# Experts of a decoder layer: row gathers issued ahead of scale gathers, the first expert's weights split before its rows, gelu's table loaded at the start, the last scatters issued tile by tile

## The chip, the cores and the metric

One core of a Trainium2 chip runs the whole program. The metric is the device time of one execution in microseconds. Three runs of the kernel before are shown, and one more execution with a profile.

## The reference

A decoder layer over 64 sequences of 128 tokens of 256 features: causal self-attention with rotary positions (16 heads), a layer norm; cross-attention both ways with a second input and a gate, a layer norm; a mixture of 16 experts with expert choice, a layer norm. Only the experts matter here. Each expert takes the 512 tokens with its highest logits, so a token may have none, one or several experts:

```
xn = xf / rms * norm_weight
logits = xn @ router_weight.T + router_bias
probs = softmax(logits)
idx = top_k(logits.T, 512)
h = gelu(xn[idx] @ fc1[e].T + fc1_bias)
y = (h @ fc2[e].T + fc2_bias) * probs[idx, e]
output[idx] += y
output /= gate_sums where a token is assigned
```

All of it is in float32.

## The kernel before

The program has four stages, each a block of its own with a barrier behind it: attention, the choice of tokens, the experts (`run_experts`, L1765), and the last layer norm (`finish`, L2035). The attention stage leaves in DRAM, for each token, a row of 272 numbers (256 normalised features and the 16 probabilities, `normed_rows`) and the residual rows (`x_rows`). The choice stage leaves one scale for each token (one over its gate sum) in DRAM and, in SBUF, the table `slot_rows` with the 512 row numbers of each expert as 128 partitions by 4.

`run_experts` does 16 experts one after the other, in pairs of two buffers: pair 0 is written out, the others run in a hardware loop on each engine. Every float32 matrix product is made of three passes over a rounded high part and the remaining low part of both operands (`PASSES`), so each operand is split in two. For one expert:

- SP loads the 1 MB of fc1 weights (L1834), the 1 MB of fc2 weights (L1836), and the biases (L1839, L1840). Each load waits until the split of the expert before has used the raw buffer, of which there is one for each matrix: fc1's for DVE's subtraction, fc2's for POOL's.
- POOL (GpSimd) gathers. It copies the expert's 4 columns of row numbers, and for each of the 4 columns issues an indirect DMA of 128 rows (L1868) and one of the 128 scales (L1870). Both count on one semaphore, `gathered`. The gathers are issued one expert ahead. Then it subtracts to get the low part of fc2's weights (L1893), and then scatters the y tiles of the expert before with 4 indirect DMAs that add to the residual rows in DRAM (L1884); each batch of four scatters waits for all four y tiles (`y_ready`). Small adds on one number (`hold`, L1853) carry the waits.
- PE transposes the rows (L1919, 8 matmuls), then does fc2 of the expert before (L1949, 96 matmuls, in 4 token tiles), then fc1 of this one (L1932, 48 matmuls, in 8 groups of 6 that use two PSUM banks in turn).
- ScalarE copies the transposed rows as high part (`xeT`, L1973), then makes the high parts of both weights (L1978, L1980), then gelu of the 8 fc1 groups (L1986, two buffers of `h_full`). It waits for both weight loads at once.
- DVE makes the gates, row probability times scale (L2009), the low part of the rows (L2012), the first y tile of the expert before (L2000, L2002), the low part of fc1's weights (L2019), the other y tiles, and then a cast and a subtraction for each gelu group (L2028, L2030).

The order on each engine is written out by hand in these functions; no scheduler moves anything. The waits that tie the engines are:

```
need(pe, gathered[k], 2 * 16 * QT * (i + 1))      # transposes: rows and scales
need(pe, gelu_ready, u - 1)                       # fc1: a bank is free again
need(act, h_ready, u - 1)                         # gelu: h_full is free again
need(pool, w_high, 2 * e + 2)                     # POOL's subtraction
need(pool, y_ready, QT * (e + 1))                 # scatters
```

The whole text of the functions that the diff touches:

## Time and profile before

| | us |
|---|---|
| median of 3 runs | 1821.99 |
| lowest and highest run | 1818.09, 1823.34 |
| profiled execution, its own time | 1816.95 |
| its span, first to last instruction | 1814.9 |
| attention and choice of tokens, to | 1313.5 |
| experts, from and to | 1314.0, 1764.9 |
| last layer norm, from and to | 1764.9, 1814.9 |

Over the span PE is busy 86%, DVE 78%, POOL 59% and ScalarE 53%. In the expert stage, 451 us long, POOL's share is above 80%. Times of the trace are counted from the start of the span. A row of the time line gives the start, the duration, engine, source line, operation, what it writes and reads, the shape, and in brackets the idle time of the engine before it with what ended it.

### The profile page before, as it was taken

Reading aid. Unit: us, or ns where it says so; the run is one execution under the profiler, and the core shown is the slowest. Engines: PE = TensorE matmul, PEld = TensorE weight load, DVE = VectorE, ACT = ScalarE, POOL = GpSimd, SP = SyncE. Lnnn points to the kernel's source line nnn. Section 1 sums busy time; section 2 is a strip of 40 time slices with the busy share of each in tenths; the row PEclk is TensorE's granted clock in tenths of the full one; section 3 lists DMA queues with packets and bytes.
Section 4 is the critical chain, followed back from the end, with each engine's and each line's share of the span. In section 5 each row is a group of like instructions: output and inputs, shape, how many; then the busy total and the mean of one; then the engine's idle time right before and its main releaser. Section 6 shows DMA issues by size and latency. Waiting matters only on the chain. (4 is left out here: it accounts for less than half of the span.)

```text
span 1814.9 us, 42582 instructions
## 1 busy us (share of the span) xinstructions
PE 1554.8 (86%) x12826; PEld 1390.8 (77%) x12826; DVE 1416.1 (78%) x3454; ACT 956.0 (53%) x2609; POOL 1072.0 (59%) x1467
## 2 busy tenths in 40 slices
PE   5899999999999999999999999634469989999950
PEld 4888988888888888888888888533458878778840
DVE  4578888888888888888888887568758777877835
ACT  2567666666665766666666666300334434433417
POOL 4556656756666665675666663300078888888733
PEclk8899999999999999999999999978779999999975
DMA  5334443443433334343343342010045444454428
GB/s 183 115 103 114 118 120 108 117 120 95 129 114 104 119 117 113 108 117 123 95 131 112 100 119 73 31 31 0 7 158 136 124 133 120 115 139 112 111 45 349
DMA packets 152994, 203.22 MB, mean 112 GB/s; under 512 B 27937, under 2 KB 130209, under 8 KB 147185
## 3 DMA queue, kind: packets, MB, share of 16 engines
q1 hardware_dynamic: 136880, 176.88, 31.3%
q0 software_dynamic: 14336, 17.35, 5.6%
q10 hardware_dynamic: 1728, 8.39, 1.1%
q8 instruction: 24, 0.39, 0.1%
q14 instruction: 26, 0.21, 0.0%
HBM read 134.28 MB, written 68.26 MB: 112 GB/s over the span
## 5 line engine op out<-in xcount | busy, mean ns | idle before, releaser
L937 ACT ACTIVATE probs_a<-bank,nmax 128x128 f32<-128x128 f32 x1024 | 297.7, 400 | 14.4 <-DVE nmax L1167 11.5
L1932 PE MATMUL cbank<-xeT,w 128*128 128x512 f32 x768 | 194.7, 411 | 33.4 <-ACT h_full L1986 27.9
L1986 ACT ACTIVATE h_full<-cbank,b 128x512 f32<-128x512 f32 x128 | 88.0, 688 | 236.3 <-PE cbank L1932 176.7
L1932 PEld LDWEIGHTS cbank<-xeT,w 128*128 128x128 f32 x768 | 148.6, 197 | 74.6 <-ACT h_full L1986 34.5
L1949 PE MATMUL cbank<-w,h 128*128 128x256 f32 x1536 | 183.0, 279 | 0.6 <-DVE h L2030 0.6
L1949 PEld LDWEIGHTS cbank<-w,h 128*128 128x128 f32 x1536 | 179.8, 188 | 1.9 <-DVE h L2030 1.0
L1167 DVE TENSOR_REDUCE nmax<-bank 128x4 f32<-128x512 f32 x256 | 174.6, 682 | 7.3 <-PE bank L626 5.8
L641 PE MATMUL bank<-ident,probs_a 128*128 128x128 f32 x1024 | 154.5, 274 | 0.8 <-ACT probs_T L947 0.7
L626 PE MATMUL bank<-kstack,qstack 128*128 128x256 f32 x512 | 151.2, 377 | 0.0
L641 PEld LDWEIGHTS bank<-ident,probs_a 128*128 128x128 f32 x1024 | 123.0, 142 | 13.6 <-ACT probs_T L947 1.2
L1884 POOL DMA_INDIRECT x_rows<-y,scatter_rows x64 | 106.7, 1667 | 18.2 <-issue 18.2
L2028 DVE CAST h<-h_full 128x512 fp32r<-128x512 f32 x128 | 88.9, 694 | 36.3 <-ACT h_full L1986 35.8
L568 PE MATMUL bank<-wqk,xT 128*128 128x512 f32 x384 | 106.0, 413 | 12.0 <-DVE wv L1135 9.8
L278 POOL TENSOR_TENSOR pool_pad<-eps_col 1x1 f32<-1x1 f32 x128 | 29.5, 231 | 133.8 <-DMA cT_raw<-in_cT 133.4
L626 PEld LDWEIGHTS bank<-kstack,qstack 128*128 128x128 f32 x512 | 98.2, 192 | 9.7
L568 PE MATMUL bank<-wg,mixedT 128*128 128x256 f32 x768 | 103.7, 283 | 2.3 <-DVE mixedT L1279 2.3
L568 PEld LDWEIGHTS bank<-wg,mixedT 128*128 128x128 f32 x768 | 95.7, 188 | 3.6 <-DVE mixedT L1279 3.1
L622 PE MATMUL bank<-mask,ident_bf 128*128 128x512 bf16 x256 | 97.8, 382 | 0.4 <-DMA kstack<-qk_halves 0.3
L462 POOL TENSOR_TENSOR by_cos<-qkb,rope_cos 128x512 f32<-128x512 f32 x64 | 81.5, 1274 | 25.6 <-DVE qkb L1143 25.6
L504 POOL TENSOR_TENSOR rstd<-mv,eps_col 128x1 f32<-128x1 f32 x64 | 12.2, 191 | 137.8 <-DVE mv L1211 137.8
L2030 DVE TENSOR_TENSOR h<-h_full,h 128x512 fp32r<-128x512 f32 x128 | 88.9, 694 | 4.4
L1176 DVE COPY probs_T<-bank 128x512 f32<-128x512 f32 x128 | 87.0, 680 | 5.2 <-PE bank L641 5.2
(258 smaller groups left out, 4431.4 us busy)
## 6 DMA issues: line engine op xcount, KB each, us to landing
qk_halves<-qkT SPq DMA_DIRECT2D x64, 512.0 KB, 2.8
w_raw<-in_w SPq DMA_DIRECT2D x32, 1024.0 KB
qstack<-qk_halves SPq DMA_DIRECT2D x192, 128.0 KB, 2.9
kstack<-qk_halves SPq DMA_DIRECT2D x384, 64.0 KB, 2.9
normed_rows<-row SPq DMA_DIRECT2D x64, 136.0 KB, 1.9
xT_raw<-in_xT SPq DMA_DIRECT2D x64, 128.0 KB, 2.4
xb<-in_x SPq DMA_DIRECT2D x32, 256.0 KB, 2.7
cT_raw<-in_cT SPq DMA_DIRECT2D x32, 256.0 KB, 3.3
```

The lines of the kernel that those rows point to most:

```text
L568: last = pe.matmul(out, stationary(a, c), moving(b, c), start=(k == 0 and c == 0), stop=(k == len(PASSES) - 1 and c == chunks - 1))
L622: pe.matmul(bank[t % 2][:], ident_bf[:], mask[:].rearrange("p h k -> p (h k)"), start=True, stop=False)
L626: last = pe.matmul(bank[t % 2][:, k * 2 * T:(k + 1) * 2 * T], qstack[:, j, tile, :], kstack[:, j, :, tile, :], start=False, stop=(k == 1))
L641: last = pe.transpose(bank[2][:, h * T:(h + 1) * T], probs_a[:, t, h], ident[:])
L937: last = act.activation(probs_a[:, t, h], bank[t % 2][:, h * T:(h + 1) * T], ACT.Exp, bias=nmax[:, UNITS * j + t, h:h + 1])
L1167: dve.tensor_reduce(out=nmax[:, UNITS * j + t], in_=bank[t % 2][:].rearrange("p (h k) -> p h k", h=HU), axis=AX_X, op=ALU.max, negate=True ...
L1884: pool.indirect_dma_start(sum_all, bass.IndirectOffsetOnAxis(ap=scatter_rows[:, k, q:q + 1], axis=0), y[:, k, q], None, compute_op=ALU.add ...
L1932: last = pe.matmul(bank[m % 2][:], w1[:, k, a, c, m * P:(m + 1) * P], xeT[:, b, c, :], start=(s == 0 and c == 0), stop=(s == 2 and c == DC ...
L1949: last = pe.matmul(bank[5 + q % 2][:, 0:D], h[:, k, a, m, q * P:(q + 1) * P], w2[:, k, b, m, :], start=(s == 0 and m == 0), stop=(s == 2 a ...
L1986: act.activation(h_full[:, m % 2], bank[m % 2][:], ACT.Gelu, bias=b1[:, k, m:m + 1]).then_inc(gelu_ready, 1)
L2028: dve.tensor_copy(h[:, k, 0, m], h_full[:, m % 2]).then_inc(h_high, 1)
L2030: dve.tensor_tensor(h[:, k, 1, m], h_full[:, m % 2], h[:, k, 0, m].bitcast(F32), ALU.subtract).then_inc(h_ready, 1)
```

## The change

In `run_experts`, four edits. (1) `gather` issues the four row gathers first and then the four scale gathers; the scales count on a semaphore of their own, `scales_in`. PE's transposes wait for the rows alone, DVE waits for the scales before it makes the gates, and POOL waits for both before it overwrites the buffers. (2) For expert 0, ScalarE makes the high parts of both weights before it copies the transposed rows, and DVE makes the low part of fc1's weights before the gates and the rows' low part. For the other experts these orders stay. (3) ScalarE starts the stage with gelu of one number, which brings the table load with it. (4) For expert 15, POOL waits for one y tile ahead of each scatter instead of for all four ahead of the first.

```diff
--- before.py
+++ after.py
@@ -1790,6 +1790,7 @@
         y = sb("y", [P, 2, QT, D])
         pool_pad = sb("pool_pad_c", [1, 10])
         pool_one = sb("pool_one_c", [1, 1])
+        gelu_pad = sb("gelu_pad", [1, 1])
         bank = [ctx.enter_context(nc.psum_tensor(f"cbank{k}", [P, 512], F32)) for k in range(7)]
 
         ident_loaded = sem("ident_loaded")
@@ -1802,6 +1803,7 @@
         gather_rows_ready = sem("gather_rows_ready")
         scatter_rows_ready = sem("scatter_rows_ready")
         gathered = [sem(f"gathered{k}") for k in range(2)]
+        scales_in = [sem(f"scales_in{k}") for k in range(2)]
         xT_done = sem("exT_done")
         xT_high = sem("exT_high")
         xT_ready = sem("exT_ready")
@@ -1858,7 +1860,8 @@
                 if isinstance(e, int) and e >= E:
                     return
 
-                need(pool, gathered[k], 2 * 16 * QT * i)
+                need(pool, gathered[k], 16 * QT * i)
+                need(pool, scales_in[k], 16 * QT * i)
                 need(pool, xT_ready, e - 1)
                 hold(k)
                 pool.tensor_copy(gather_rows[:, k], slot_rows[:, bass.ts(e, 1)].rearrange("p o q -> p (o q)")).then_inc(gather_rows_ready, 1)
@@ -1867,8 +1870,9 @@
                 for q in range(QT):
                     pool.indirect_dma_start(xe[:, k, q], None, rows_all, bass.IndirectOffsetOnAxis(ap=gather_rows[:, k, q:q + 1], axis=0)
                                             ).then_inc(gathered[k], 16)
+                for q in range(QT):
                     pool.indirect_dma_start(scales[:, k, q], None, scale_all, bass.IndirectOffsetOnAxis(ap=gather_rows[:, k, q:q + 1], axis=0)
-                                            ).then_inc(gathered[k], 16)
+                                            ).then_inc(scales_in[k], 16)
 
             def scatter(i, k):
 
@@ -1876,11 +1880,15 @@
                 need(pool, scattered[k], 16 * QT * i)
                 hold(4 + k)
                 pool.tensor_copy(scatter_rows[:, k], slot_rows[:, bass.ts(e, 1)].rearrange("p o q -> p (o q)")).then_inc(scatter_rows_ready, 1)
-                need(pool, y_ready, QT * (e + 1))
+                last = isinstance(i, int) and e == E - 1
+                if not last:
+                    need(pool, y_ready, QT * (e + 1))
                 need(pool, scattered[1 - k], 16 * QT * (i + k))
                 need(pool, scatter_rows_ready, e + 1)
                 hold(6 + k)
                 for q in range(QT):
+                    if last:
+                        need(pool, y_ready, QT * e + q + 1)
                     pool.indirect_dma_start(sum_all, bass.IndirectOffsetOnAxis(ap=scatter_rows[:, k, q:q + 1], axis=0), y[:, k, q], None,
                                             compute_op=ALU.add).then_inc(scattered[k], 16)
 
@@ -1911,7 +1919,7 @@
 
             def transpose_rows(i, k):
                 e = 2 * i + k
-                need(pe, gathered[k], 2 * 16 * QT * (i + 1))
+                need(pe, gathered[k], 16 * QT * (i + 1))
                 need(pe, xT_ready, e)
                 last = None
                 for c in range(DC):
@@ -1963,21 +1971,32 @@
 
         @block.scalar
         def _(act):
+            act.wait_ge(ident_loaded, 16)
+            act.activation(gelu_pad[:], ident[0:1, 0:1], ACT.Gelu)
+
+            def weights_out(i, k):
+
+                e = 2 * i + k
+                need(act, w_loaded, 32 * e + 32)
+                need(act, fc1_done, FC * (e - 1))
+                act.activation(w1[:, k, 0].rearrange("p c n -> p (c n)"), w1_raw[:], ACT.Copy).then_inc(w_high, 1)
+                need(act, fc2_done, QT * (e - 1))
+                act.activation(w2[:, k, 0].rearrange("p c n -> p (c n)"), w2_raw[:], ACT.Copy).then_inc(w_high, 1)
+
             def pair(i):
                 for k in range(2):
                     e = 2 * i + k
+                    first = isinstance(i, int) and e == 0
+                    if first:
+                        weights_out(i, k)
                     need(act, xT_done, e + 1)
                     need(act, fc1_done, FC * e)
                     last = None
                     for c in range(DC):
                         last = act.activation(xeT[:, 0, c], bank[3 + c][:], ACT.Copy)
                     last.then_inc(xT_high, 1)
-                    need(act, w_loaded, 32 * e + 32)
-
-                    need(act, fc1_done, FC * (e - 1))
-                    act.activation(w1[:, k, 0].rearrange("p c n -> p (c n)"), w1_raw[:], ACT.Copy).then_inc(w_high, 1)
-                    need(act, fc2_done, QT * (e - 1))
-                    act.activation(w2[:, k, 0].rearrange("p c n -> p (c n)"), w2_raw[:], ACT.Copy).then_inc(w_high, 1)
+                    if not first:
+                        weights_out(i, k)
                     need(act, b_loaded[k], 32 * (i + 1))
                     for m in range(FC):
                         u = FC * e + m
@@ -2001,11 +2020,20 @@
                     need(dve, y_step, u + 1)
                     dve.tensor_scalar(y[:, k, q], y[:, k, q], gates[:, k, q:q + 1], None, ALU.mult).then_inc(y_ready, 1)
 
+            def w1_low(i, k):
+
+                need(dve, w_high, 2 * (2 * i + k) + 1)
+                dve.tensor_tensor(w1[:, k, 1].rearrange("p c n -> p (c n)"), w1_raw[:], w1[:, k, 0].rearrange("p c n -> p (c n)").bitcast(F32),
+                                  ALU.subtract).then_inc(w1_ready, 1)
+
             def pair(i):
                 for k in range(2):
                     e = 2 * i + k
+                    first = isinstance(i, int) and e == 0
+                    if first:
+                        w1_low(i, k)
                     need(dve, xT_high, e + 1)
-
+                    need(dve, scales_in[k], 16 * QT * (i + 1))
                     dve.tensor_tensor(gates[:, k].unsqueeze(2), xe[:, k, :, bass.ds(D + e, 1)], scales[:, k], ALU.mult).then_inc(gates_ready, 1)
                     last = None
                     for c in range(DC):
@@ -2015,9 +2043,8 @@
                     previous = (i, 0) if k == 1 else (i - 1, 1) if not isinstance(i, int) else None
                     if previous is not None:
                         outputs(*previous, range(1))
-                    need(dve, w_high, 2 * e + 1)
-                    dve.tensor_tensor(w1[:, k, 1].rearrange("p c n -> p (c n)"), w1_raw[:], w1[:, k, 0].rearrange("p c n -> p (c n)").bitcast(F32),
-                                      ALU.subtract).then_inc(w1_ready, 1)
+                    if not first:
+                        w1_low(i, k)
                     if previous is not None:
                         outputs(*previous, range(1, QT))
```

What this does to the order on the engines, at three places.

ScalarE (ACT), from the start of the expert stage through expert 0: before,

```order
L1973 ACTIVATE xeT<-cbank 128x512 x2
L1978 ACTIVATE w<-w_raw 128x2048
L1980 ACTIVATE w<-w_raw 128x2048
L1986 ACT_TABLE_LOAD
L1986 ACTIVATE h_full<-cbank,b 128x512 x8
```

and now (`w<-w_raw` are the high parts of the weights, `xeT<-cbank` the copies of the transposed rows):

```order
L1975 ACT_TABLE_LOAD
L1975 ACTIVATE gelu_pad<-ident_c 1x1
L1982 ACTIVATE w<-w_raw 128x2048
L1984 ACTIVATE w<-w_raw 128x2048
L1996 ACTIVATE xeT<-cbank 128x512 x2
L2005 ACTIVATE h_full<-cbank,b 128x512 x8
```

The table load stands first, and both weights ahead of the rows.

POOL, the gathers of expert 0 and 1 at the start of the stage: before,

```order
L1868 DMA xe<-normed_rows,gather_rows 128x272
L1870 DMA scales<-gate_scale_rows,gather_rows 128x1
L1868 DMA xe<-normed_rows,gather_rows 128x272
L1870 DMA scales<-gate_scale_rows,gather_rows 128x1
L1868 DMA xe<-normed_rows,gather_rows 128x272
L1870 DMA scales<-gate_scale_rows,gather_rows 128x1
L1868 DMA xe<-normed_rows,gather_rows 128x272
L1870 DMA scales<-gate_scale_rows,gather_rows 128x1
L1853 TENSOR_TENSOR pool_pad_c<-pool_one_c 1x1
```

and now:

```order
L1871 DMA xe<-normed_rows,gather_rows 128x272 x4
L1874 DMA scales<-gate_scale_rows,gather_rows 128x1 x4
L1855 TENSOR_TENSOR pool_pad_c<-pool_one_c 1x1
```

Eight issues stay eight; the four rows stand first. It is the same for every expert.

POOL, the scatters of expert 15 at the end of the stage, with their waits (the listing calls a semaphore by the first name its number had in the program: y_ready is lgT_stored before and row_stored0 after): before,

```order
L1853 TENSOR_TENSOR pool_pad_c<-pool_one_c 1x1 [waits row_stored0]
L1878 COPY scatter_rows<-slot_rows 128x4
L1853 TENSOR_TENSOR pool_pad_c<-pool_one_c 1x1 [waits scatter_rows_ready,row_stored1,lgT_stored]
L1884 DMA x_rows<-y,scatter_rows 8192x256 x4
L1768 UNCONDITIONAL_BRANCH [waits row_stored0,row_stored1]
```

and now:

```order
L1855 TENSOR_TENSOR pool_pad_c<-pool_one_c 1x1 [waits x2_stored0]
L1882 COPY scatter_rows<-slot_rows 128x4
L1855 TENSOR_TENSOR pool_pad_c<-pool_one_c 1x1 [waits scatter_rows_ready,x2_stored1]
L1892 DMA x_rows<-y,scatter_rows 8192x256 [waits row_stored0] x4
L1768 UNCONDITIONAL_BRANCH [waits x2_stored0,x2_stored1]
```

The wait for y moved from the add ahead of the four scatters into each of them.

## Rows read from the trace of the kernel before

**Rows 1.** Time in windows: busy us of each engine (instructions), PEclk, DMA share, GB/s; mid-experts.

```profile
1500.00:1600.00 100.00, 91.87 (x592) 81.72 (x590) 75.45 (x106) 38.35 (x45) 86.27 (x74) 0.98 0.46 118
```

**Rows 2.** Time line: start, us, engine, line, operation; POOL's subtraction of expert 14.

```profile
1700.13 4.61 POOL L1893 TENSOR_TENSOR w<-w_raw,w 128x2048 fp32r<-128x2048 f32 x1
```

**Rows 3.** Time line, DVE, POOL and PE in the period of expert 5.

```profile
1452.16 2.27 DVE L2019 TENSOR_TENSOR w<-w_raw,w 128x2048 fp32r<-128x2048 f32 x1
...
1452.43 2.83 POOL L1868 DMA_INDIRECT xe<-normed_rows,gather_rows  x1 [0.30 <-issue]
...
1461.52 4.59 POOL L1893 TENSOR_TENSOR w<-w_raw,w 128x2048 fp32r<-128x2048 f32 x1
...
1461.91 4.50 DVE L2028 CAST h<-h_full 128x512 fp32r<-128x512 f32 x1 [1.39 <-ACT h_full L1986]
...
1467.97 5.87 PE L1932 MATMUL cbank<-xeT,w 128*128 128x512 f32 x24 [2.70 <-ACT h_full L1986]
```

**Rows 4.** Time line, POOL and PE, expert 7.

```profile
1514.36 4.60 POOL L1893 TENSOR_TENSOR w<-w_raw,w 128x2048 fp32r<-128x2048 f32 x1
...
1521.01 5.87 PE L1932 MATMUL cbank<-xeT,w 128*128 128x512 f32 x24 [1.48 <-ACT h_full L1986]
```

**Rows 5.** Time line, POOL's gathers and PE's transposes of expert 0.

```profile
1314.97 1.23 POOL L1868 DMA_INDIRECT xe<-normed_rows,gather_rows  x1 [0.24 <-issue]
...
1322.78 0.95 POOL L1868 DMA_INDIRECT xe<-normed_rows,gather_rows  x1 [0.31 <-issue]
...
1326.46 1.94 PE L1919 MATMUL cbank<-ident_c,xe 128*128 128x128 f32 x8 [19.00 <-DMA scales<-gate_scale_rows,gather_rows]
```

**Rows 6.** Time line, ScalarE, DVE and PE up to fc1 of expert 0.

```profile
1328.44 1.09 ACT L1973 ACTIVATE xeT<-cbank 128x512 fp32r<-128x512 f32 x2 [27.36 <-PE cbank L1919]
...
1329.63 1.28 DVE L2012 TENSOR_TENSOR xeT<-cbank,xeT 128x512 fp32r<-128x512 f32 x2
...
1331.21 1.91 ACT L1980 ACTIVATE w<-w_raw 128x2048 fp32r<-128x2048 f32 x1
...
1333.79 4.61 PE L1932 MATMUL cbank<-xeT,w 128*128 128x512 f32 x12 [5.39 <-DVE w L2019]
```

**Rows 7.** The b2 load: issue, landing (line L1840); DMA queues from 1320 to 1321.

```profile
1315.79 0.63 SPq L1840 DMA_DIRECT2D b<-in_b  x1
...
DMA to landing us min/median/max: 7.6/7.6/7.6
...
DMA packets 64, 0.41 MB, mean 409 GB/s; under 512 B 0, under 2 KB 0, under 8 KB 30
...
q0 software_dynamic: 30, 0.13, 31.5%
```

**Rows 8.** Time line, POOL, PE and DVE, experts 0 to 2.

```profile
1336.97 4.61 POOL L1893 TENSOR_TENSOR w<-w_raw,w 128x2048 fp32r<-128x2048 f32 x1
...
1338.81 3.06 PE L1932 MATMUL cbank<-xeT,w 128*128 128x512 f32 x12 [0.41 <-ACT h_full L1986]
...
1343.43 5.86 PE L1932 MATMUL cbank<-xeT,w 128*128 128x512 f32 x24 [1.57 <-ACT h_full L1986]
...
1353.76 2.29 DVE L2019 TENSOR_TENSOR w<-w_raw,w 128x2048 fp32r<-128x2048 f32 x1
...
1354.97 5.55 POOL L1893 TENSOR_TENSOR w<-w_raw,w 128x2048 fp32r<-128x2048 f32 x1 [2.42 <-ACT w L1980]
...
1388.12 0.18 POOL L1853 TENSOR_TENSOR pool_pad_c<-pool_one_c 1x1 f32<-1x1 f32 x1 [0.78 <-DVE y L2002]
```

**Rows 9.** Tail of the experts, time line; last row: line L1768, POOL's DRAIN.

```profile
1736.45 11.57 PE L1949 MATMUL cbank<-w,h 128*128 128x256 f32 x96 [0.56 <-DVE h L2030]
...
1748.52 0.35 DVE L2002 TENSOR_SCALAR y<-y,gates 128x256 f32<-128x256 f32 x1
...
1754.89 1.55 POOL L1884 DMA_INDIRECT x_rows<-y,scatter_rows  x1 [0.31 <-issue]
...
L1768 POOLq DRAIN  x1: 5615/5615/5615, 1759.0 to 1759.0; - x1
```

## The prediction

> **Names.** w1_high, w1_low, w2_high and w2_low are the splits of an expert's weights, h_low and xT_low the subtractions for the activations and the transposed rows; (n) is the expert. "POOL's subtraction" is w2_low. About 0.3% (5.5 us) is what a measurement of this kernel can tell from no change.
>
> **What bounds the kernel now.** I read the engine table by windows first, then the time lines of POOL, PE and DVE in the expert stage, the head of that stage, and its tail. Everything before 1313.5 us is untouched by the diff, and so is the last stage.
>
> In a window in the middle of the experts PE is busy 92% and POOL 86% [rows 1]. The 86% hides that POOL never waits: its gaps are the 0.30 us between two DMA issues, put down to "issue". From POOL's subtraction of expert 5, at 1461.52, to that of expert 14, at 1700.13, there are 9 periods of 26.51 us [rows 2, 3]. In one period stand eight gather issues (0.95 us each [rows 5], except one that lies over DVE's w1_low and takes 2.83), the subtraction (4.6) and four scatter issues (1.55 each and more) [rows 9]. PE alone would need twice 5.9 us for fc1, 11.6 for fc2, 23.4 in all, and the short transposes [rows 3, 9]. What holds it back is POOL: DVE's cast of h_full started after POOL's subtraction takes 4.50 us and is let go only when the subtraction ends, and PE then idles 2.70 us behind ScalarE's gelu [rows 3]. PE resumes 1.86 us behind the end of POOL's subtraction there (1466.11 to 1467.97), and 2.05 us behind it two experts on (1518.96 to 1521.01), where its stall was 1.48 us only [rows 3, 4]. So **in the loop PE is locked to POOL**, and what a change makes of the head counts only as far as it brings POOL forward.
>
> At the head PE waits till 1326.46 us for the last scale gather, issued 1.25 us behind the last row gather at 1322.78 [rows 5]. Then the chain is transposes, ScalarE's two copies, w1_high and w2_high, DVE's w1_low behind w1_high, fc1 at 1333.79 [rows 5, 6]. At the tail POOL waits for the fourth y tile (DVE ends it at 1748.87) and then issues four scatters, the last at 1754.89; its DRAIN takes 5.615 us from 1759.0, and the last stage begins behind it [rows 9].
>
> **The change: row gathers first.** The last row gather of expert 0 is issued where the second scale gather stood pair by pair: the fourth issue, three steps of 1.25 us earlier, at 1319.0 instead of 1322.78. The rows don't land 3.75 us earlier: the first gather, issued at 1314.97, moved its first bytes only after 1320, behind the weights of SP's queue, whose last bias landed 7.6 us after its issue at 1315.8 [rows 5, 7]. Weights and biases are 2.3 MB, the four row gathers 0.56 (4 x 128 rows of 1,088 bytes); from 1316 on, at the 0.41 MB/us of that stretch [rows 7], both are through at 1323. I put the last row at 1322.9 and the transposes at 1323.2 to 1325.2 (they take 1.94). The Trainium skill (DMA: Bandwidth & Descriptors, Queues, rings and completion order) says that an engine goes round-robin between the queues that have work, packet by packet; by it the rows would be in earlier and the weights later by the rows' share, up to 0.42 MB or 1 us, which is as much off the 5.0 us of the next part and off the sum at most. Rows 7 speak against it for the first gather, which stood still for 4 us.
>
> **Weights first.** b2, last on SP's queue, landed at 1323.4 (7.6 behind 1315.8), so both weights are in at about 1322.5. ScalarE then needs 3.7 us for the two splits (1.91 each, 0.1 overlapped) and is free at 1326.2; the transposes are ready before that. From the start of its xeT copies to the end of DVE's xT_low are 2.47 us (1328.44 to 1330.91), PE follows 0.15 behind [rows 5, 6]: fc1(0) starts at 1328.8 instead of 1333.79, **5.0 us earlier**. w1_low (2.29) lies beside w2_high. Ends: weights in at 1321.7 gives 5.8, at 1323.5 gives 4.0.
>
> **Gelu table early.** The load (1.28 us) moves under the wait for the weights. It stood before the first gelu, but PE waited only 0.41 us behind it, as the next bank was free [rows 8]: -0.4.
>
> **What comes in its place.** POOL has 16 gathers to issue before w2_low(0), at 1336.97, and neither their number nor their start changes. DVE's w1_low(0), right behind w1_high (1331.3 before), moves to 1324.5; POOL was issuing gathers there before and is after, so it holds one issue as before. So w2_low(0) now falls 8 us into fc1(0) instead of 3, and blocks the casts fully: a stall of 2.7 us as in rows 3 instead of 1.57 [rows 8], +1.1. fc2(0) thus starts 4.3 us earlier; with the casts that queue after the block I take 4.1.
>
> **POOL in the head.** This is the term that decides. The gathers of expert 2 start after w2_low(0) as before; POOL was through with them at 1352.55 and waited 2.42 us for w2_high(1) [rows 8]. That wait goes, but w1_low(1), at 1353.76 before, comes to about 1349.7 and now lies over a gather issue, which is then 1.88 us longer (2.83 - 0.95, rows 3). So w2_low(1) starts near 1354.4 and, without the DVE work that stretched it to 5.55, ends at 1359.0 instead of 1360.5. Behind it DVE has two y operations left (0.35 us each and more [rows 9]) instead of four, so the scatter of expert 0 comes 2.2 us earlier; that of expert 1, which waited 0.78 us for y [rows 8], gains up to 0.7 on that. I take **2.5 us**. The ends are 0 (POOL's gathers hold it where it was) and 4.1 (PE's whole gain reaches POOL). The Trainium skill (SBUF — State Buffer, Who interferes with whom) has it that a tensor_tensor with both inputs in SBUF takes only the read side of the pair it shares with GpSimd, and descriptor generation the write side. By it the gather issue under w1_low would not grow and the gain would be 3.9; the 2.83 us speaks against it here.
>
> **The loop.** From the second scatter POOL runs without a wait, so the 2.5 us stay as they are to expert 14, and PE follows. Eight issues stay eight. Each gather gets one wait more (scales_in, always long satisfied) and in half of them a register operation less. A satisfied wait shows nowhere; the nearest is the gap of 0.30 us before an issue [rows 3]. 13 gathers lie on POOL's chain: 0 to +3.9, I take 0 as the register operation goes. Four row gathers in a row have no row either; four scatters in a row keep the same gap, 0.31 us [rows 9], and a scale gather of 4 bytes a row costs what a row gather of 1,088 does (they alternate at one step of 1.25 us), so the descriptors, not the bytes, set the price: 0. The wait of DVE for the scales hides: they are issued before POOL's subtraction, one expert ahead, and in the head 2.5 us before xT_low.
>
> **The tail.** The y tiles become ready with the quarters of fc2, 11.57 us for 96 matmuls, so 2.8 to 2.9 us apart, the last at 1748.87 [rows 9]; a scatter issue takes 1.55, so the first three hide. The fourth starts at 1749.0 instead of 1754.89: **-5.9**. What lies behind it, to the DRAIN's start at 1759.0, and the DRAIN stay. Bounds for the DRAIN, which no other row shows with DMAs before it: it keeps its 5.6, or it goes with the number of scatters outstanding and loses up to 4.2 (three quarters).
>
> **Sum:** -2.5 - 5.9 = -8.4 us. The profiled execution took 1816.95 us (span 1814.9), so it would be 1808.5; the median of the three runs stands 5.0 above it at 1821.99, and I carry the difference over: **1813.5 us**.
>
> **Rivals. A: POOL swallows the head.** The scatter of expert 0 doesn't come earlier, since the displaced DVE work costs POOL all it gained; only the tail counts: -5.9, 1816.1. For it: POOL's first wait ends at 1354.97, 40 us into the stage. Against: that wait and the one at 1388.12 [rows 8] both end on work that comes earlier. 15%.
>
> **B: PE's gain goes through.** No collision of w1_low(1) with a gather: -4.1 - 5.9 = -10.0, 1812.0. It is also the case of the Trainium skill's page on SBUF. The collision depends on a microsecond of phase. 12%.
>
> **C: the DRAIN shrinks** with the scatters spread over the last fc2: -8.4 - 4.2 = -12.6, 1809.4. For: nothing of the kind in the other stage ends, where POOL had no DMAs. 8%.
>
> **D, slower: row gathers in a row cost POOL more.** If an issue behind another of its kind costs what a scatter does, 1.55 instead of 0.95 [rows 9, 5], three a period over 13 gathers are +23.4 us on the bounding engine: 1822.0 - 8.4 + 23.4 = 1837.0. It decides from 0.22 us an issue, where 39 of them eat the 8.4. Against it is that the price doesn't depend on bytes. 4%.
>
> **E: the tail doesn't do what it says**: the scatter issues between DVE's y operations hold each other and the last y is late by an issue (1.6 us), the head as forecast: -6.8, 1815.2. Against: 1.55 us fit in the 2.0 us that DVE's two y operations leave of a quarter [rows 9]. 5%.
>
> My forecast has the remaining 56%.
>
> **How the numbers follow.** The predicted time is the forecast's, 1813.5. From the bounds of its terms it reaches from 1810 to 1817; with rival A and two thirds of its bound for the waits the upper end is 1818.5, and with most of C the lower is 1808. That leaves out D and a part of C. Faster by over 0.3% means under 1816.5: the forecast nearly whole (0.52), B, C, and a third of A and most of E: 0.80. Within 0.3%: 0.16. Slower: 0.04.
>
> **What would show it.** In the profile after: transposes of expert 0 at 1323 and fc1(0) at 1328.8; no table load after the weights; w2_low(0) still at 1337 with a PE stall near 2.7 behind it; w2_low(1) at 1354.4 with one longer gather issue before it; the scatter of expert 1 at 1386.3; the period still 26.5; the four last scatters 2.8 us apart, the DRAIN 5.6. Wrong would be: a period changed by more than 0.2 us (rival D or the waits), w2_low(2) where it was (A), PE resuming otherwise than 1.9 us behind POOL's subtraction in the loop.

## The result

| | median us | lowest and highest | runs |
|---|---|---|---|
| before | 1820.40 | 1818.09, 1825.12 | 6 |
| after | 1808.76 | 1805.40, 1815.13 | 6 |

The ratio is 0.9936, with a 95% interval from 0.9912 to 0.9961. That is 11.6 us less, and by the interval 7 to 16. The forecast was 8.4 us less and 1813.5 us, with a range from 1808 to 1818.5 us. A second, longer comparison (below) gave 0.9966, from 0.9945 to 0.9987, so 6 us less. The scatter of the runs is nearly as wide as the largest step of the change and wider than the others: in the longer comparison 35 runs of the kernel before lie between 1808.97 and 1830.16 us, with a standard deviation of 4.8. Hence the steps are read inside the expert stage, from the traces. The profiled execution of the changed kernel took 1808.07 us with a span of 1806.1.

### The profile page after: what moved, and what is told of

It is laid out like the page before. It is cut to its first block and busy times, and to the rows that moved or that the text cites. A ratio compares the mean times of both kernels' runs of the same rounds, so it can differ in the third digit from the quotient of the medians.

```text
span 1806.1 us, 42605 instructions
## 1 busy us (share of the span) xinstructions
PE 1560.4 (86%) x12826; PEld 1393.9 (77%) x12826; DVE 1415.0 (78%) x3454; ACT 958.3 (53%) x2610; POOL 1070.7 (59%) x1467
## 5 line engine op out<-in xcount | busy, mean ns | idle before, releaser
L1940 PE MATMUL cbank<-xeT,w 128*128 128x512 f32 x768 | 200.7, 421 | 25.1 <-ACT h_full L2005 22.3
L1940 PEld LDWEIGHTS cbank<-xeT,w 128*128 128x128 f32 x768 | 153.2, 203 | 67.4 <-ACT h_full L2005 28.1
```

The source lines that it names most:

```text
L1940: last = pe.matmul(bank[m % 2][:], w1[:, k, a, c, m * P:(m + 1) * P], xeT[:, b, c, :], start=(s == 0 and c == 0), stop=(s == 2 and c == DC ...
```

## The profile after, read against the rows of before

The stages ahead of the experts ended 1.5 us earlier in this execution (POOL's first instruction of the stage starts at 1312.49 instead of 1313.99). To compare with rows of before, take 1312.49 or 1313.99 off; such differences are called "into the stage" below.

The head, time line of the changed kernel (answers to rows 5 and 6):

```profile
1313.48 1.23 POOL L1871 DMA_INDIRECT xe<-normed_rows,gather_rows  x1 [0.24 <-issue]
...
1317.54 0.95 POOL L1871 DMA_INDIRECT xe<-normed_rows,gather_rows  x1 [0.30 <-issue]
...
1321.44 1.91 ACT L1982 ACTIVATE w<-w_raw 128x2048 fp32r<-128x2048 f32 x1 [6.93 <-DMA w_raw<-in_w]
...
1322.84 1.94 PE L1927 MATMUL cbank<-ident_c,xe 128*128 128x128 f32 x8 [16.80 <-DMA xe<-normed_rows,gather_rows]
...
1323.38 2.29 DVE L2026 TENSOR_TENSOR w<-w_raw,w 128x2048 fp32r<-128x2048 f32 x1 [11.40 <-ACT w L1982]
...
1323.51 2.21 POOL L1855 TENSOR_TENSOR pool_pad_c<-pool_one_c 1x1 f32<-1x1 f32 x1
...
1325.06 1.06 ACT L1996 ACTIVATE xeT<-cbank 128x512 fp32r<-128x512 f32 x2
...
1326.23 1.28 DVE L2040 TENSOR_TENSOR xeT<-cbank,xeT 128x512 fp32r<-128x512 f32 x2
...
1327.57 12.25 PE L1940 MATMUL cbank<-xeT,w 128*128 128x512 f32 x42 [2.79 <-DVE xeT L2040]
```

The fourth row gather is issued at 1317.54, and the transposes start 10.35 us into the stage; before, the wait for the last scale gather held them until 1326.46, which is 12.47 into it, so they are 2.1 us earlier. ScalarE starts on the weights at 1321.44, which would be 1322.9 on the clock of before (forecast 1322.5), and fc1(0) starts 15.08 us into the stage instead of 19.80, **4.7 us earlier** (forecast 5.0). The 2.21 us add on POOL is a small place holder (0.18 us by itself): it starts 0.13 us after DVE's w1_low and ends when w1_low ends, so POOL's second batch of gathers starts later. In the kernel before w1_low(0) lay over an issue of that second batch:

```profile
1332.02 2.44 POOL L1870 DMA_INDIRECT scales<-gate_scale_rows,gather_rows  x1 [0.30 <-issue]
```

That cost POOL 1.5 us (2.44 instead of 0.94), and the held add costs 2.0, so the difference is 0.5 us.

POOL's subtraction and what it does to DVE and PE, time line of the changed kernel (answers to rows 8):

```profile
1336.25 4.59 POOL L1901 TENSOR_TENSOR w<-w_raw,w 128x2048 fp32r<-128x2048 f32 x1
...
1336.39 4.75 DVE L2055 CAST h<-h_full 128x512 fp32r<-128x512 f32 x1 [0.25 <-ACT h_full L2005]
...
1342.70 2.93 PE L1940 MATMUL cbank<-xeT,w 128*128 128x512 f32 x6 [2.88 <-ACT h_full L2005]
```

And the same stretch by windows; the columns are busy us of PE, PEld, DVE, ACT and POOL with instructions, the granted clock, the DMA share and GB/s:

```profile
1340.00:1342.70 2.70, 0.00 (x1) 0.01 (x1) 2.63 (x4) 0.69 (x1) 2.47 (x5) 0.99 0.30 55
...
1342.70:1345.60 2.90, 2.90 (x7) 2.21 (x8) 2.31 (x5) 0.69 (x1) 2.29 (x3) 0.50 0.88 342
```

The subtraction starts 23.76 us into the stage (22.98 before). DVE's cast beside it takes 4.75 us, PE stands still for 2.88, and in the 2.9 us behind this stop the granted clock is 0.50, the lower of its two levels (1.2 GHz): 6 matmuls take 2.93 us. Before, the stop was 1.57 us and the next 24 matmuls took 5.86 us, which is the full clock (0.244 us each). So fc2(0) starts 34.05 us into the stage instead of 35.93: of the 4.7 us only 1.9 are left.

POOL, and one operation of DVE, through the experts 1 and 2, time line of the changed kernel (answers to rows 8):

```profile
1351.39 2.10 POOL L1874 DMA_INDIRECT scales<-gate_scale_rows,gather_rows  x1 [0.30 <-issue]
...
1353.04 5.27 DVE L2021 TENSOR_SCALAR y<-y,gates 128x256 f32<-128x256 f32 x1
...
1353.51 4.63 POOL L1901 TENSOR_TENSOR w<-w_raw,w 128x2048 fp32r<-128x2048 f32 x1
...
1359.84 0.18 POOL L1855 TENSOR_TENSOR pool_pad_c<-pool_one_c 1x1 f32<-1x1 f32 x1 [1.36 <-DVE y L2021]
...
1360.18 1.65 POOL L1892 DMA_INDIRECT x_rows<-y,scatter_rows  x1 [0.16 <-issue]
...
1386.40 1.63 POOL L1892 DMA_INDIRECT x_rows<-y,scatter_rows  x1 [0.16 <-issue]
```

The fourth scale gather lies over w1_low(1), as forecast, and takes 2.10 us. The subtraction of expert 1 follows without a wait at 41.02 us into the stage; before it was 40.98 after its wait of 2.42. The y operation of DVE that lies beside it takes 5.27 us instead of 0.35 and ends 0.17 us behind it, so two y tiles are still to be made when the subtraction ends, and POOL waits 1.36 us for them. In the kernel before it was the same: 4.26 us for this y operation, and a wait of 1.35. The scatter of expert 0 starts 47.69 us into the stage instead of 48.56, 0.9 us earlier and not 2.2. The scatter of expert 1 starts at 73.91 instead of 74.83: **0.9 us earlier, not 2.5**.

The loop (answers to rows 2 to 4), time line of the changed kernel in the periods of experts 5 to 7:

```profile
1477.40 2.31 DVE L2026 TENSOR_TENSOR w<-w_raw,w 128x2048 fp32r<-128x2048 f32 x1
...
1478.64 1.89 POOL L1874 DMA_INDIRECT scales<-gate_scale_rows,gather_rows  x1 [0.30 <-issue]
...
1490.95 5.86 PE L1940 MATMUL cbank<-xeT,w 128*128 128x512 f32 x24 [0.23 <-ACT h_full L2005]
...
1501.53 2.27 DVE L2026 TENSOR_TENSOR w<-w_raw,w 128x2048 fp32r<-128x2048 f32 x1
...
1501.79 2.83 POOL L1871 DMA_INDIRECT xe<-normed_rows,gather_rows  x1 [0.30 <-issue]
...
1517.34 8.67 PE L1940 MATMUL cbank<-xeT,w 128*128 128x512 f32 x24 [2.71 <-ACT h_full L2005]
```

In both periods one gather issue starts under w1_low and ends 0.82 us behind its end, but in one it started 1.24 us into w1_low and takes 1.89, in the other 0.26 us into it and takes 2.83. PE's stop is 0.23 us in one and 2.71 in the other. Here long and short periods of POOL's subtraction mostly take turns, about 25.4 and 26.6 us (one is 27.36), and from expert 2 to 14 the mean is 26.14 us instead of 26.48. Over 12 periods that is 4.1 us which the forecast did not have.

The 8.67 us of the last row, where 24 matmuls at the full clock take 5.86, are the clock again, as its window shows:

```profile
1517.30:1520.30 3.00, 2.96 (x7) 2.38 (x8) 2.58 (x5) 0.69 (x1) 2.69 (x2) 0.50 0.97 368
```

In the kernel before the two stops in rows 3 and 4 are followed by groups of 5.87 us; but one period after the first of them its time line has

```profile
1494.35 7.36 PE L1932 MATMUL cbank<-xeT,w 128*128 128x512 f32 x24 [2.60 <-ACT h_full L1986]
```

with a stop about as long as the 2.70 at 1467.97. Of the 12 stops over 1.2 us that PE has behind h_full in the kernel before, five are followed by 7.20 to 7.42 us for 24 matmuls, seven by 5.86 or 5.87; in this execution of the changed kernel all eight are followed by slow ones, and in its second execution (after_again) seven of eleven. So the slower clock behind a stop is not a mark of the changed kernel alone.

The tail (answers to rows 9), time line of the changed kernel, and the DRAIN of POOL (line L1768):

```profile
1736.42 1.58 POOL L1892 DMA_INDIRECT x_rows<-y,scatter_rows  x1 [4.33 <-DVE y L2021]
...
1739.15 1.55 POOL L1892 DMA_INDIRECT x_rows<-y,scatter_rows  x1 [1.15 <-DVE y L2021]
...
1744.17 0.35 DVE L2021 TENSOR_SCALAR y<-y,gates 128x256 f32<-128x256 f32 x1
...
1744.80 1.55 POOL L1892 DMA_INDIRECT x_rows<-y,scatter_rows  x1 [1.27 <-DVE y L2021]
...
1755.21 7.34 SPq L2098 DMA_DIRECT2D total_d<-x_rows  x12
```

```profile
L1768 POOLq DRAIN  x1: 6105/6105/6105, 1748.9 to 1748.9; - x1
```

The scatter issues are 2.8 us apart, each right behind its y tile; the last starts 0.28 us after the end of the last y operation (1744.52), before it was 6.0. From the end of the last matmul to the last stage were 16.86 us, now 11.56. POOL's DRAIN takes 6.105 us instead of 5.615.

## The experiments

The theories of the first batch. **Theory 1:** POOL bounds the loop, the gathers' order in it is worth nothing, and a period's length follows from where w1_low falls on the grid of gather issues. **Theory 2:** row gathers first make the loop shorter by themselves. **Theory 3:** the faster loop of the changed kernel was chance of one execution. In the second batch, **theory A** is that POOL's lateness swallows the head's gain, **rival B** that PE loses it by its stop and the slower clock behind it.

The parts alone, each made from the kernel before. order_only has the gathers' new order and the semaphores for it, as in the change (PE's transposes wait for the rows alone here too):

```diff
-                need(pool, gathered[k], 2 * 16 * QT * i)
+                need(pool, gathered[k], 16 * QT * i)
+                need(pool, scales_in[k], 16 * QT * i)
...
+                for q in range(QT):
                     pool.indirect_dma_start(scales[:, k, q], None, scale_all, bass.IndirectOffsetOnAxis(ap=gather_rows[:, k, q:q + 1], axis=0)
-                                            ).then_inc(gathered[k], 16)
+                                            ).then_inc(scales_in[k], 16)
...
+                    need(dve, scales_in[k], 16 * QT * (i + 1))
```

head_only has the weights of expert 0 first on ScalarE and DVE, and the gelu on one number ahead of them:

```diff
+            act.activation(gelu_pad[:], ident[0:1, 0:1], ACT.Gelu)
...
+                    first = isinstance(i, int) and e == 0
+                    if first:
+                        weights_out(i, k)
...
+                    if first:
+                        w1_low(i, k)
```

tail_only has the scatters of the last expert piece by piece:

```diff
-                need(pool, y_ready, QT * (e + 1))
+                last = isinstance(i, int) and e == E - 1
+                if not last:
+                    need(pool, y_ready, QT * (e + 1))
...
                 for q in range(QT):
+                    if last:
+                        need(pool, y_ready, QT * e + q + 1)
```

> Row gathers ahead of scale gathers on their own semaphore, nothing else of the change. Theory 1 (POOL bounds the loop, and its period is set by where DVE's w1_low falls on the grid of gather issues, 25.4 us where the issue under it takes 1.9 us and 26.6 us where it takes 2.8 us; the order of gathers as such is worth nothing): transposes of expert 0 start 2.1 us earlier in the stage and fc1(0) as much, POOL's chain moves under 1 us, the mean period stays near 26.5 us, 0 to 2 us faster than the kernel before. Theory 2 (row gathers first shorten the loop by themselves): mean period 26.14 us as in the change, 4 us faster or more.

> Weights of expert 0 split first, and the gelu table early, gathers and scatters as before. Transposes then still wait for the last scale gather (12.5 us into the stage) and fc1(0) starts 2.7 us earlier than before. Theory 1: the phase between PE and POOL changes, so the period may fall into either pattern; 0 to 5 us faster. Theory 2: mean period 26.5 us as before, at most 1 us faster.

> Only the last expert's scatters piece by piece. All theories: loop as before (mean period near 26.5 us); the last scatter issue starts 0.1 to 0.2 us after the last y tile instead of 6.0 us after it. If the stage's closing DRAIN on POOL keeps its 5.6 us: 5.8 us faster. If it grows as in the change (6.1 us): 5.3 us faster. If it hides part of the scatters: under 4 us faster.

after_again is the changed kernel once more.

> The change once more. Theories 1 and 2: the mean period from expert 2 to 14 is again near 26.14 us with 25.4 and 26.6 in turn, 9 to 12 us faster than before. Theory 3 (the faster loop was chance of one execution): the mean period is anywhere between 26.0 and 26.6 us, and the times of the rounds scatter by 4 us or more.

Measured, on one chip, against 35 runs of before (median 1818.13):

| kernel | median us | ratio | 95% interval |
|---|---|---|---|
| order_only | 1819.10 | 0.9998 | 0.9976 to 1.0020 |
| head_only | 1817.81 | 1.0008 | 0.9984 to 1.0032 |
| tail_only | 1810.55 | 0.9962 | 0.9940 to 0.9983 |
| after_again | 1811.49 | 0.9966 | 0.9945 to 0.9987 |

The tail alone gives as much as the whole change. The head's two parts give nothing that these runs resolve, alone or on top of the tail.

order_only went against its expectation in the head. Its fc1(0) started 17.18 us into the stage, 2.6 us earlier than before (2.1 expected), but fc2(0) at 37.08, 1.2 us **later**, and POOL's chain moved by more than the 1 us expected, the wrong way. Time line of order_only and, below it, one of its windows:

```profile
1331.03 8.63 PE L1935 MATMUL cbank<-xeT,w 128*128 128x512 f32 x24 [5.39 <-DVE w L2022]
...
1336.49 5.39 DVE L2033 TENSOR_TENSOR h<-h_full,h 128x512 fp32r<-128x512 f32 x1
...
1336.73 4.59 POOL L1896 TENSOR_TENSOR w<-w_raw,w 128x2048 fp32r<-128x2048 f32 x1
...
1342.71 7.41 PE L1935 MATMUL cbank<-xeT,w 128*128 128x512 f32 x24 [3.05 <-ACT h_full L1989]
```

```profile
1344.00:1346.00 2.00, 2.00 (x6) 1.58 (x5) 1.72 (x5) 0.69 (x1) 1.62 (x2) 0.51 0.97 363
```

fc1(0), being earlier, ran into POOL's subtraction, which starts where it always did (22.88 us into the stage). DVE's h_low, with two inputs in SBUF, took 5.39 us beside it instead of 0.69, PE stopped for 3.05 us, and the clock was 0.51 behind the stop. The scatter of expert 1 was 1.3 us later than before (76.12 against 74.83 us into the stage).

Then the loop by itself: two more executions of the kernel before, and the change without the new order of the gathers (no_order: the changed kernel with the lines of order_only's diff undone).

> The kernel before once more, for its loop. If the mean period is chance of one execution (theory 3), it is some value between 26.0 and 26.5 us, with the long and short periods in another sequence than in the first trace. If the 26.48 us belongs to the kernel, it is 26.45 to 26.5 again. The scatter of expert 1 starts 74.8 to 75.3 us into the stage and the DRAIN takes 5.615 us in both cases.

> As before_look, a third execution of the kernel before: tells how far the end of the last fc2, 434.0 us into the stage in the first trace and 430.8 in tail_only, scatters with the same code. Theory 3: anywhere in 430 to 436 us.

> The change without the new order of the gathers (weights first, table early, scatters piece by piece stay). If the order is worth its 2 us of fc1(0): end of the last fc2 about 1 us later than in the change. If POOL decides: the same within the scatter of 2 us. In both, the DRAIN is 5.615 us again instead of 6.105, as in the three kernels that count rows and scales together, and the stage ends 10.9 us after fc2 instead of 11.5; 6 to 8 us faster than before.

no_order: 1812.69 us against 1820.03, ratio 0.9949 (0.9927 to 0.9970), so 9 us less where 6 to 8 were expected, with an interval from 5 to 13. Its DRAIN and the 10.97 us between fc2 and the last stage are as expected. In the table all times are us into the stage, read from the time lines; the mean period is that of POOL's subtraction from expert 2 to 14.

| execution | fc1(0) | fc2(0) | scatter of expert 1 | mean period | fc2 ends | fc2 end to last stage | DRAIN |
|---|---|---|---|---|---|---|---|
| before | 19.80 | 35.93 | 74.83 | 26.48 | 434.03 | 16.86 | 5.615 |
| before_look | 19.87 | 36.00 | 74.92 | 26.47 | 434.19 | 16.76 | 5.615 |
| before_look2 | 19.70 | 35.84 | 74.81 | 26.23 | 431.23 | 16.81 | 5.615 |
| tail_only | 19.68 | 35.81 | 75.22 | 26.16 | 430.77 | 10.92 | 5.615 |
| order_only | 17.18 | 37.08 | 76.12 | 26.32 | 435.13 | 17.25 | 6.105 |
| head_only | 16.86 | 36.22 | 75.62 | 26.19 | 432.87 | 16.69 | 5.615 |
| no_order | 16.92 | 35.00 | 74.42 | 26.48 | 435.04 | 10.97 | 5.615 |
| after | 15.08 | 34.05 | 73.91 | 26.14 | 431.18 | 11.56 | 6.105 |
| after_again | 14.94 | 33.57 | 73.85 | 26.30 | 432.80 | 11.54 | 6.105 |

The first four have the same code up to the tail, and their mean periods go from 26.16 to 26.48 us, which is nearly the whole span of the table (26.14 to 26.48). So **theory 3 holds**: a mean period of 26.14 us doesn't belong to the change, and nothing speaks for theory 2: order_only has 26.32, inside the spread of the old order, and the ratio of order_only shows no gain, though its interval just reaches 4 us. The end of the last fc2 moves by 3.4 us from one execution of the same code to another, more than the 1 us that the head brings at the second scatter.

The same nine traces bear out theory 1's reading of one period. They have 108 periods between expert 2 and 14. In 28 of them the gather issue that w1_low's end falls into took 1.89 to 2.16 us, and these are the 28 shortest periods, 25.14 to 25.92 us. In the other 80 it took 2.52 to 3.03 us, and the period is 26.07 to 27.40. In all 108 that issue ended 0.81 to 0.83 us behind w1_low. The eleven longest, 27.06 to 27.40 us, have in addition a wait of POOL for y of 0.63 to 0.78 us, so POOL doesn't run wholly without waits in the loop. What shifts w1_low on the grid from one period to the next was not worked out.

Where the loop's bound lies was tried with two variants of the changed kernel, each with its new head and with the old one (the kernels named old_head: first is False, and there is no gelu on one number); the rows are gathered first in all of them. no_scales has no scale gathers and no waits on them, so it leaves out the division by the gate sum:

```diff
-                for q in range(QT):
-                    pool.indirect_dma_start(scales[:, k, q], None, scale_all, bass.IndirectOffsetOnAxis(ap=gather_rows[:, k, q:q + 1], axis=0)
-                                            ).then_inc(scales_in[k], 16)
...
+            dve.memset(scales[:], 1.0).then_inc(scales_in[0], 1)
```

w2_on_dve moves the subtraction w2_low from POOL to DVE, between the y operations of the expert before:

```diff
-                    need(pool, w_high, 2 * e + 2)
-                    pool.tensor_tensor(w2[:, k, 1].rearrange("p c n -> p (c n)"), w2_raw[:], w2[:, k, 0].rearrange("p c n -> p (c n)").bitcast(F32),
-                                       ALU.subtract).then_inc(w2_ready, 1)
...
-                        outputs(*previous, range(1, QT))
+                        outputs(*previous, range(1, 2))
+                    need(dve, w_high, 2 * e + 2)
+                    dve.tensor_tensor(w2[:, k, 1].rearrange("p c n -> p (c n)"), w2_raw[:], w2[:, k, 0].rearrange("p c n -> p (c n)").bitcast(F32),
+                                      ALU.subtract).then_inc(w2_ready, 1)
+                    if previous is not None:
+                        outputs(*previous, range(2, QT))
```

> The change without any scale gather: scales are set to 1 once, so the division by the gate sum is left out. Theory A (POOL's issues and subtraction bound the loop): POOL's period loses 4 issues of 1.25 us and falls to 21.3 us, under PE's own 24, so POOL waits for y again and the mean period from expert 2 to 14 is 24.0 to 24.6 us; some 25 us faster than the change. If the loop were bound by PE and DVE and POOL only filled its time: 26.1 to 26.5 us as before, no gain.

> As no_scales, but the weights of expert 0 are split behind the rows and the gelu table is loaded at the first gelu, as before the change. Theory A (the head's 4.7 us at fc1(0) are lost because POOL is late): with POOL relieved all of it comes through, 4 to 5 us slower than no_scales at the end of the last fc2. Rival B (more than half is lost on PE itself, by the stall behind POOL's subtraction and the slower clock after it, 4.7 us at fc1(0) but 2.1 at fc2(0)): 2 us slower.

> The change with the subtraction for fc2's weights moved from POOL to DVE, behind the second y tile; the result stays exact. POOL loses 4.6 us a period and no longer blocks the casts, DVE gains 2.3. Theory A: mean period 23.6 to 24.3 us, PE without stalls, 27 to 33 us faster than the change. If DVE becomes the bound instead: over 25 us.

> As w2_on_dve with the head of the kernel before. Neither POOL's lateness nor the block of the casts is there, so by theory A and by rival B alike fc1(0), fc2(0) and the end of the last fc2 come 4 to 5 us later than in w2_on_dve. Under 2 us would mean that a third cause eats the head's gain.

w2_on_dve_5 is w2_on_dve again, with more runs.

> The subtraction for fc2's weights on DVE, on top of the change, with more rounds for its ratio: period 23.3 to 23.5 us again, 36 to 45 us faster than the kernel before (ratio 0.975 to 0.98).

| kernel | median us | ratio to before | fc1(0) | fc2(0) | mean period | fc2 ends |
|---|---|---|---|---|---|---|
| no_scales | 1778.95 | 0.9773 (0.9711 to 0.9835) | 19.39 | 33.30 | 23.43 | 396.23 |
| no_scales_old_head | 1777.47 | 0.9744 (0.9683 to 0.9805) | 17.58 | 32.08 | 23.35 | 393.71 |
| w2_on_dve | 1780.24 | 0.9790 (0.9735 to 0.9845) | 14.95 | 29.21 | 23.32 | 390.47 |
| w2_on_dve_old_head | 1770.71 | 0.9730 (0.9688 to 0.9772) | 17.20 | 31.81 | 23.39 | 393.88 |
| w2_on_dve_5 | 1769.63 | 0.9721 (0.9684 to 0.9758) | 14.92 | 29.19 | 23.36 | 391.30 |

(The mean period is of POOL's subtraction in the first two, of fc1's start in the others.) **Theory A's ground holds:** with 5 us less of issues on POOL, or 4.6 us less of subtraction, the period falls to 23.4 us, and the kernel takes 38 to 50 us less. The expectations were too careful: 24.0 to 24.6 us for the period of no_scales, 23.6 to 24.3 for w2_on_dve, and 36 to 45 us less for w2_on_dve_5, which gave 50. In w2_on_dve a window in the middle of the experts reads

```profile
1500.00:1600.00 100.00, 100.00 (x640) 89.54 (x639) 78.07 (x127) 44.31 (x53) 82.60 (x79) 1.00 0.57 138
```

and in no_scales the same one reads

```profile
1500.00:1600.00 100.00, 100.00 (x654) 90.27 (x653) 82.54 (x119) 41.47 (x49) 76.22 (x65) 1.00 0.58 151
```

In both PE is busy without a gap and the clock is at 1.00: the loop has gone over to PE's own time, close to the 23.4 us that the prediction added up from rows 3 and 9 without the short transposes. In no_scales POOL still has its subtraction, so PE's stops don't need it gone; it lies elsewhere there, over a y operation (4.26 us instead of 0.35, at 1522.16) and not over the casts. In w2_on_dve POOL waits for y again, from the list of waits between 1450 and 1600 us (us in total, times, longest):

```profile
POOL pool_pad_c L1855 <- DVE y L2018: 4.9, 7, 0.8
```

The head in it: PE goes through fc1(0) in one piece,

```profile
1330.10 13.64 PE L1937 MATMUL cbank<-xeT,w 128*128 128x512 f32 x48 [3.17 <-DVE xeT L2037]
```

and from its start to fc2(0) are 14.3 us, in the changed kernel 19.0 (15.08 to 34.05). The weights-first head alone is worth 2.25 us at fc1(0) (17.20 - 14.95), 2.6 at fc2(0) and 2.6 to 3.4 at the end of the last fc2: once POOL neither blocks nor bounds, the head's gain goes through in the trace. The runs don't bear it out: w2_on_dve came 9.5 us above its pair with the old head, and w2_on_dve_5, measured in another comparison, 1 us below it, with overlapping intervals, so 3 us can't be told there. My expectation of 4 to 5 us had left out that both kernels of the pair have the rows first, which brings the other 2.6 us (19.80 before, 17.20 in the one with the old head).

The pair without scale gathers missed its expectation and is no test of the head: the new head was slower at fc1(0) by 1.8 us and at the end by 2.5. Time line of no_scales, in the head:

```profile
1331.34 4.97 DVE L2032 TENSOR_TENSOR gates<-xe,scales 128x4 f32<-128x4 f32 x1 [0.40 <-ACT xeT L1992]
...
1331.78 4.50 POOL L1897 TENSOR_TENSOR w<-w_raw,w 128x2048 fp32r<-128x2048 f32 x1
...
1337.57 13.28 PE L1936 MATMUL cbank<-xeT,w 128*128 128x512 f32 x48 [7.57 <-DVE xeT L2035]
```

With only four issues to make for each expert, POOL came to its subtraction at 1331.78, 0.44 us after the recorded start of the gates. The gates, 4 elements a partition with two inputs in SBUF (0.16 us in the changed kernel), ended with it, after 4.97 us, and fc1(0) was held with them.

## Why the prediction was right and wrong

- **What bounds the kernel: right.** Shown: the loop is POOL's (w2_on_dve and no_scales). PE's long stops come where POOL's subtraction lies over DVE's casts, and none is left in the middle of w2_on_dve, which has no such subtraction, or of no_scales, where it lies over a y operation.
- **The tail, -5.9 us: right** as far as the DRAIN. 16.81 us on average between fc2 and the last stage in three executions of before, 10.92 in tail_only, so -5.9. Rival E didn't happen, each issue fits between DVE's operations.
- **The DRAIN stays 5.6 us: missed by 0.5.** It is 6.105 us in every kernel with the scale gathers on their own semaphores and 5.615 in every kernel that counts them with the rows. Rival C (it shrinks) is out for the spread scatters: tail_only and no_order keep the 5.615. The change's tail is worth 5.3 us.
- **fc1(0) 5.0 us earlier: right**, 4.7 and 4.9. The rows' landing was put 1.1 us too early, the weights' 0.4, and the weights bound, as said. The table's 0.4 us came as well: fc1(0) starts with 42 matmuls in one piece.
- **fc2(0) 4.1 us earlier: missed**, 1.9 and 2.4. The stall was 2.88 as forecast (2.7), but the term "a stall of 2.7 us instead of 1.57, +1.1" left out the clock: it fell to 0.50 behind the stop, which adds 1.5 us to 6 matmuls (2.93 for 1.46), and POOL's subtraction itself came 0.4 to 0.8 us later.
- **POOL in the head, 2.5 us: missed**, 0.9 and 1.0, in the term that the prediction called the deciding one. The collision of w1_low(1) with a gather issue came as drawn, and cheaper (1.15 us, forecast 1.88). Two other steps failed. POOL's part of the head did not stay as it was: "it holds one issue as before" was 0.5 us too cheap, the gathers of expert 2 started 0.8 us later, and one of them took 1.47 us instead of 0.95. And DVE did not have two y operations left instead of four, as POOL's subtraction held DVE's second y operation to its own end (5.27 us); the wait of 1.36 us for y stayed, 0.7 us of the forecast.
- **"The 2.5 us stay as they are to expert 14": missed.** The period is not a fixed sum of durations. It is 25.1 to 25.9 us or 26.1 to 27.4, depending on where w1_low starts on the grid of issues, and the sequence differs between executions of the same code. This is a spread of 3 to 4 us at the end of the stage; it was kind in the first trace, whose mean period changed by 0.34 us, more than the 0.2 that the prediction had named as a sign of being wrong.
- **Rivals A and D.** A had the scatter of expert 0 where it was; it came 0.9 and 1.3 us earlier in the two executions, so the head is not swallowed whole, but of the 2.5 us forecast less than half reaches the scatter of expert 1, and the times of tail_only and after_again (0.9962 and 0.9966) don't tell the forecast from A. D is out: row gathers in a row took 0.95 us at one step of 1.25 us, as before.
- **The sum, -8.4 us.** By the table, tail 5.3 and head about 1 give 6.3, near the 6 us of the longer comparison. The 11.6 us of the first have an interval that reaches to 7. That the forecast lies between the two is partly luck: the head was put 1.5 us too high, the tail 0.6. The measured median, 1808.76 us, is 0.8 us above the lower end of the range, and nearest to what rival C would have given (1809.4), whose mechanism did not happen. The 3.9 us that the prediction gives for the head without the collision don't follow from the terms shown there either: 2.5 and 1.88 are 4.4, above its own bound of 4.1, which is what rival B uses.
- **The Trainium skill's rules.** SBUF — State Buffer, Who interferes with whom: that descriptor generation is not held by a tensor_tensor is not what these runs show, an issue under w1_low ended 0.82 us behind it in both rows of the loop above; that a tensor_tensor with two inputs in SBUF contends with a GpSimd operation that reads SBUF is what they show (5.39 and 4.97 us). In the changed kernel the packets of POOL's gathers had 7.2% of the DMA engines' time from 1316 to 1319 and those of SP's queue, the weights', 92.4%, then 43.3% and 44.5% from 1319 to 1322, with the fourth gather issued at 1317.54: about equal shares show only from 1319 on. Whether the gathers' queue had packets to offer before that isn't shown. DMA: Bandwidth & Descriptors, Queues, rings and completion order, has an engine take turns between the queues that have work, packet by packet. By that rule the prediction would have had the rows in ahead of its forecast and the weights behind it; the rows came 1.1 us behind it, the weights 0.4.

A better kernel than both is w2_on_dve: 0.9721 of before in the comparison with more runs, 50 us less. With the old head it is as fast within the scatter of the runs (0.9730).

## What to carry to other kernels

An engine at 86% can be the bound: here POOL's gaps were those between its own issues, and a gain elsewhere counted only by what it moved on POOL. An operation moved earlier meets other neighbours: say for each engine what it now runs beside, above all where two engines hold each other, and look at more than one stop of the matmuls before costing the next, since the clock behind it may be the lower one. Work that waits for a whole batch at the end of a stage, and is issued one by one, was the one part of this change that the runs resolve, 5 to 6 us; relieving the bounding engine brought 38 to 50.

## What the runs showed of the hardware

- The closing DRAIN on POOL took the same time in each execution of a program: 5.615 us in those of before, head_only, tail_only and no_order, 6.105 in all those with the new order of the gathers and its two semaphores more, 3.328 in those without the scale gathers (128 indirect DMAs instead of 192). Whether the semaphores or the order make the 0.49 us, and what POOL does in that time, was not told apart.
- Behind a stop of PE the granted clock fell to 0.50 in some cases and not in others, and the stop's length doesn't tell which: in the kernel before, 24 matmuls took 5.87 us behind a stop of 2.70 and 7.36 behind one of 2.60; in the changed kernel 7.41 behind one of 1.82. What decides it stays open.
- A DVE operation of 4 elements a partition took 4.97 us while a GpSimd subtraction ran, where 0.16 us is its time alone. The other way round, a 1x1 add on POOL took 2.21 us instead of 0.18 under DVE's w1_low.
- A gather issue of POOL that was under way when DVE's w1_low (128x2048, two inputs in SBUF) ended took until 0.81 to 0.83 us behind that end, in all 108 periods read.
